# Prefix product in two column ranges, with roots and output tables moved to GpSimd, in a conditioned sequence layer on eight cores

## The chip, the cores and the metric

One Trainium2 chip, all eight cores. Four sequences of 1024 tokens; two cores share a sequence, each computes 512 tokens of it. The metric is the time of one execution on the device in microseconds, that of the slowest core; lower is better.

## The reference

Everything is float32. For each sequence, with x of 1024 x 512 and a conditioning vector t of 512:

```python
mod = t @ Wm + bm                                  # six vectors of 512
y_mod = ln(y) * (1 + scale_a) + shift_a
Lam_bar = exp(Lam * dt); B_bar = ((Lam_bar - 1) / Lam)[:, None] * Bc     # 128 complex states
xs = scan(x_l = Lam_bar * x_(l-1) + B_bar @ u_l)   # along the tokens
a_y = 2 * real(xs @ Cc.T) + D_diag * u
y = y + gate_a * a_y
y_norm = ln(y) * (1 + scale_c) + shift_c           # scale_c, shift_c = t @ Wc + bc
y_mod = y_norm * (1 + scale_ff) + shift_ff
out = y + gate_ff * (gelu(y_mod @ W1 + b1) @ W2 + b2)
```

`ln` subtracts the mean over the 512 channels and divides by the square root of variance + 1e-5. The hidden width is 2048.

## The kernel before

Each core takes 512 tokens as four tiles of 128 (TILES = 4, HTILES = 2, so two halves of 256, HTOK), 512 channels as four chunks of 128 (KD = 4).

**The prefix.** The state of a sequence's second core at its first token depends on the first core's 512 tokens. Each core therefore loads these too ("prefix", four tiles, in reverse order), normalizes them, scales them by a parameter of the modulation A1, multiplies them with B (`pre_b_products`, L586, into banks 4 and 5) and sums the result over the tokens against a table of decay and angle (`pre_c`, `pre_s`; DVE, L1228 to L1240). The first core computes the same with a table of zeros. Then comes the core's own part: x is normalized, turned by TensorE (`turn_x`, L681), scaled and shifted into u1 (ScalarE, `own_input`, L924) and multiplied with B (`own_b_product`, L598, first call L693); VectorE rotates the product by an angle table, runs the recurrence with the real radius, rotates back with the output tables `out_c`, `out_s` (`real_states`, L1295), and TensorE multiplies with C and adds the skip term (`skip_product`, `c_product`, L706 to L720). VectorE adds the residual and takes y's statistics (`residual`, L1322, first half L1357 to L1364), normalizes y, and TensorE turns it (`turn_y`, L729).

**The feed-forward part** follows in 48 steps in an order written out in SCHEDULE: W1's product with the operands split in a high and a low part (L768, L769, L777), gelu on ScalarE, W2's product (L574 to L576). The high parts of weights are made by ScalarE (L854), W1's low parts by GpSimd (`split_w1`, L539), W2's by VectorE (L1384).

**Order of the work.** Each engine executes its instructions in the order in which the program lists them; semaphores order the engines among themselves. A helper `then` waits for its own instruction, `side` does not, `settle` (VectorE) waits for all so far. All loads stand in SyncE's queue (L391 to L431): the small table, four prefix tiles, the spread conditioning vector, A1's weights, B, x, the weights of S1 and of the gate GA, C, four blocks of the feed-forward modulations, then W1 and W2 by groups of 1 MB.

**Modulations** (`mod_rows`, L608, and `a1_rows`, L617): t, spread over 32 columns (`cond`), is the stationary operand and the weights stream; ScalarE copies the rows (`ff_rows`), TensorE turns them, VectorE sums the strips (`a1_sums`, L1149; `strip_sums`, L1144). A1 is needed ahead of the prefix product, S1 ahead of u1, GA for C and the skip term.

**TensorE** (L659 to L702): 56 transposes of the identity matrix that no one reads (BEFORE_DATA), prefix tiles 2 and 3, A1's rows, prefix tile 0, A1's turn, tile 1, the prefix product over all 512 columns for each chunk with S1's rows between its last two matmuls, S1's turn, x's four tiles, GA's rows, the own product.

**VectorE** (L1110 to L1242): exp(log_step), statistics of four prefix tiles, their reciprocal deviations by a Newton chain of nine instructions (`rsqrt`, L1058), normalization of tiles 2 and 3 (ScalarE: 0 and 1), the sine and cosine series on a grid of 32 columns, statistics of x, again `rsqrt`, normalization of x's tiles 0 and 1 (ScalarE: 2 and 3), the decay (`tensor_tensor_scan`, L1196), near and far prefix tables, S1's sums, sums of the prefix, and between them the output tables from two products that ScalarE made (L921, L922).

**GpSimd** (L472 to L568): the angle, reduced in turns and spread over the grid (L484 to L503), six products and sums for the angle tables cos and sin of 128 x 256 (L506 to L511), the gain (L514 to L523), the sums of the tables (L526 to L536). Then, and here the order matters:

```python
pool.wait_ge(minus_im_ready, 1)
split_w1(0)
for i in range(HTILES):
    pool.wait_ge(y_moments_ready, i + 1)
    ...  # deviation of y's tile i, by a power of -0.5
pool.wait_ge(y_normed, HTILES)
for f in range(1, W1_BEFORE_INPUT):
    split_w1(f)
```

**ScalarE** (L885 to L933): a table load, the exponential for the radius (argument reduction, a polynomial of seven terms, L888 to L890), normalizations, the copies of the rows, the prefix's u (L909), the far products of the tables, u1.

## Time and profile before

| | us |
|---|---|
| median of three timed runs | 163.02 |
| the three runs | 163.02, 146.76, 164.03 |
| the profiled execution | 146.96 |
| its span, first to last instruction, slowest core (7) | 145.2 |
| spans of all eight cores | 144.0 to 145.2 |
| TensorE busy in the span | 137.4 (95%) |
| VectorE / ScalarE / GpSimd busy | 98.4 / 74.0 / 44.0 |

The profile is of one execution and shows core 7, the slowest. Times inside it count from the start of the span. PE is TensorE's matmul, PEld its weight load, DVE VectorE, ACT ScalarE, POOL GpSimd, SP SyncE; a q behind a name is the engine's queue of DMA issues. A float32 matmul that is not split by the program stands as two records, a transpose as one. The granted clock is 0.997 to 1.000 of full on all cores.

### The profile page before, as it was taken

To read this page: it belongs to the slowest core of one execution; us is meant where nothing else is said; L and a number is where in the kernel's file an instruction comes from. 1 tells how busy PE (TensorE), PEld (TensorE's weight loads), DVE (VectorE), ACT (ScalarE), POOL (GpSimd) and SP (SyncE) were. 2 spreads that over 40 slices of the span, in tenths; PEclk is the share of its full clock that TensorE was granted. 3 is DMA by queue.
4 is the path that set the end of the run, shared out by engine and by line. 5 is a ranking of instruction groups with operands and counts; after the bars stand their busy time and mean duration, and the time that the engine had idled before them with its cause. 6 is when DMAs were issued, how large, how long until landed. Compare 5 with 4: busy or idle time off the path is not lost.

```text
span 145.2 us, 2411 instructions; the slowest of 8 cores (144.0 to 145.2 us)
## 1 busy us (share of the span) xinstructions
PE 137.4 (95%) x858; PEld 114.4 (79%) x858; DVE 98.4 (68%) x263; ACT 74.0 (51%) x161; POOL 44.0 (30%) x77
## 2 busy tenths in 40 slices
PE   2998899999997999999999999999999999999992
PEld 2995444688325989989989999899899989989981
DVE  1889888989776799999998953835322117464292
ACT  4197708979215987778744546732322323432500
POOL 3271592400065396454333340000000029600000
PEclk9999999999999999999999999999999999999998
DMA  7799999999999999697006500000000140001204
GB/s 123 205 308 288 358 325 340 331 321 337 302 390 318 323 312 272 191 233 280 2 0 114 179 0 0 0 5 0 0 0 1 14 63 2 0 0 73 76 0 145
DMA packets 6540, 22.61 MB, mean 156 GB/s; under 512 B 768, under 2 KB 2304, under 8 KB 4736
## 3 DMA queue, kind: packets, MB, share of 16 engines
q1 hardware_dynamic: 6384, 22.32, 50.5%
q8 instruction: 7, 0.11, 0.3%
q10 hardware_dynamic: 144, 0.13, 0.3%
q14 instruction: 5, 0.04, 0.1%
HBM read 21.40 MB, written 1.05 MB: 155 GB/s over the span
## 4 chain that ended last, share of the span: by engine, by line
PE 66%; DMA 19%; SPq 7%; POOL 1%; ACT 1%; DVE 1%; issue 1%; DVEq 0%; POOLq 0%
DMA w_raw<-h_w 19%; PE bank L768 11%; PE bank L574 11%; PE bank L575 11%; PE bank L576 11%; PE bank L769 11%; PE bank L777 10%; SPq L382 3%; SPq L398 2%; SPq L393 1%; PE bank L732 1%; POOL w_lo L470 1%; ACT w_hi L854 0%; POOL rstd L551 0%; ACT u_hi L860 0%
## 5 line engine op out<-in xcount | busy, mean ns | idle before, releaser
L1035 DVE TENSOR_TENSOR h_lo<-bank,h_hi 128x256 fp32r<-128x256 f32 x30 | 12.6, 421 | 30.7 <-ACT h_hi L854 30.7
L768 PE MATMUL bank<-u_hi,w_hi 128*128 128x256 f32 x128 | 32.3, 285 | 0.6 <-ACT u_hi L860 0.5
L470 POOL TENSOR_TENSOR w_lo<-w_raw,w_hi 128x512 fp32r<-128x512 f32 x16 | 21.8, 1370 | 34.4 <-ACT w_hi L854 33.6
L769 PE MATMUL bank<-u_hi,w_lo 128*128 128x256 f32 x128 | 32.0, 283 | 0.0
L768 PEld LDWEIGHTS bank<-u_hi,w_hi 128*128 128x128 f32 x128 | 24.3, 190 | 2.5 <-issue 0.9
L769 PEld LDWEIGHTS bank<-u_hi,w_lo 128*128 128x128 f32 x128 | 24.4, 191 | 1.1
L854 ACT ACTIVATE h_hi<-bank 128x256 fp32r<-128x256 f32 x30 | 11.5, 384 | 26.4 <-PE bank L576 26.1
L574 PE MATMUL bank<-w_hi,h_hi 128*128 128x512 f32 x60 | 23.7, 395 | 0.0
L575 PE MATMUL bank<-w_lo,h_hi 128*128 128x512 f32 x60 | 23.7, 395 | 0.0
L576 PE MATMUL bank<-w_hi,h_lo 128*128 128x512 f32 x60 | 23.3, 389 | 0.0
L989 ACT ACTIVATE bank<-bank,small 128x256 f32<-128x256 f32 x32 | 14.3, 446 | 16.7 <-PE bank L777 16.6
L777 PE MATMUL bank<-u_lo,w_hi 128*128 128x256 f32 x128 | 20.4, 283 | 0.0
L854 ACT ACTIVATE w_hi<-w_raw 128x512 fp32r<-128x512 f32 x32 | 18.5, 624 | 2.9 <-DMA w_raw<-h_w 2.9
L777 PEld LDWEIGHTS bank<-u_lo,w_hi 128*128 128x128 f32 x128 | 17.6, 192 | 0.0
L1035 DVE TENSOR_TENSOR w_lo<-w_raw,w_hi 128x512 fp32r<-128x512 f32 x16 | 15.3, 966 | 0.4
L576 PEld LDWEIGHTS bank<-w_hi,h_lo 128*128 128x128 f32 x60 | 11.3, 188 | 2.6
L574 PEld LDWEIGHTS bank<-w_hi,h_hi 128*128 128x128 f32 x60 | 11.4, 190 | 1.5
L575 PEld LDWEIGHTS bank<-w_lo,h_hi 128*128 128x128 f32 x60 | 11.4, 190 | 1.3
L661 PE MATMUL bank<-small 128*128 128x128 f32 x56 | 8.8, 336 | 2.8 <-DMA small<-h_small 2.8
L464 POOL TENSOR_TENSOR row_b<-ff_row,row_b 128x512 f32<-128x512 f32 x1 | 1.3, 1286 | 33.3 <-DMA ff_row<-ff_gate_row 33.3
L661 PEld LDWEIGHTS bank<-small 128*128 128x128 f32 x56 | 8.6, 179 | 2.8 <-DMA small<-h_small 2.8
L593 PE MATMUL bank<-pre_u,b_raw 128*128 128x512 f32 x16 | 7.4, 603 | 0.7 <-ACT pre_u L857 0.7
(190 smaller groups left out, 201.6 us busy)
## 6 DMA issues: line engine op xcount, KB each, us to landing
mod_w<-h_mod SPq DMA_DIRECT2D x7, 1024.0 KB, 20.4
w_raw<-h_w SPq DMA_DIRECT2D x7, 1024.0 KB, 16.7
prefix<-h_prefix SPq DMA_DIRECT2D x4, 256.0 KB, 4.8
x<-h_x SPq DMA_DIRECT2D x4, 256.0 KB, 11.6
w_raw<-h_w SPq DMA_DIRECT2D x1, 768.0 KB, 30.2
out_y<-x SPq DMA_DIRECT2D x3, 256.0 KB, 2.0
b_raw<-h_b SPq DMA_DIRECT2D x1, 512.0 KB, 10.0
c_nat<-h_c SPq DMA_DIRECT2D x1, 512.0 KB, 17.8
```

Of the source, the lines that this page charges most:

```text
L470: return nc.gpsimd.tensor_tensor(o, a, b, ALU.subtract)
L574: nc.tensor.matmul(dst, w_hi, v_hi, start=first, stop=False)
L575: nc.tensor.matmul(dst, w_hi, v_lo, start=False, stop=False)
L576: return nc.tensor.matmul(dst, w_lo, v_hi, start=False, stop=last)
L593: last = nc.tensor.matmul(bank[PRE_B[c]][:], b_raw[:, k, c], pre_u[:, k], start=(k == 0), stop=(k == KD - 1))
L661: nc.tensor.transpose(bank[A1_BANKS[0][1]][:, tile(n % KD)], unit, unit)
L768: nc.tensor.matmul(hidden(step), w1_hi[g][:, k, part], u_hi[:, k, tokens(step)], start=(j == 0), stop=False)
L769: nc.tensor.matmul(hidden(step), w1_lo[g][:, k, part], u_hi[:, k, tokens(step)], start=False, stop=False)
L777: last = nc.tensor.matmul(hidden(step), w1_hi[g][:, k, part], u_lo[:, k, tokens(step)], start=False, stop=(j == KD - 1))
L854: return nc.scalar.activation(o, a, ACT.Copy)
L989: nc.scalar.activation(hidden(step), hidden(step), ACT.Gelu_apprx_tanh, bias=small[:, SM_B1 + f:SM_B1 + f + 1]).then_inc(gelu_done, 1)
L1035: return nc.vector.tensor_tensor(o, a, b, op)
```

## The change

- The prefix's u and its product with B are computed in two ranges of 256 columns, tiles 0 and 1 first, tiles 2 and 3 second; three of the first range's four chunks stand ahead of the second tiles' turns, the fourth behind them. The turned tiles go to banks 6, 7 and 0, 1. S1's rows follow the product, S1's turn follows x's first two tiles.
- The loads of prefix tiles 2 and 3 stand behind A1's weights and B. The load of `cond` is gone; ScalarE spreads four columns of the small table.
- VectorE's Newton chain is kept for prefix tiles 0 and 1. The deviations of prefix tiles 2 and 3 (one column each) and of x (four columns in one instruction, behind the angle tables) are made by GpSimd with a power. VectorE normalizes prefix tiles 0, 2, 3 and x's tiles 0, 1, 3, ScalarE prefix tile 1 and x's tile 2. The grid's turns are computed by VectorE instead of GpSimd.
- The output tables are made by six GpSimd instructions; two of ScalarE and two of VectorE go.
- GpSimd makes both deviations of y ahead of W1's low parts 0 and 1, which follow without a wait for y's normalization.
- ScalarE's polynomial has its last three terms and the radius behind the first range of u. BEFORE_DATA is 38 instead of 56. The last four records of the own product stand behind the turn of y's tile 1.

```diff
         C_BANK = 6
-        BEFORE_DATA = 56
+        BEFORE_DATA = 38
         A1_BANKS, S1_BANKS, GATE_BANKS = ((0, 1), (2, 3)), (6, 7), (6, 7)
-        PRE_ON_VECTOR, X_ON_VECTOR, X_ON_SCALAR = range(HTILES, TILES), range(HTILES), range(HTILES, TILES)
+        X_ON_VECTOR, X_ON_SCALAR = (0, 1, 3), (2,)
+        PRE_TURN_BANKS = (6, 0)
...
-                sp.dma_start(prefix[:, i], prefix_in[i]).then_inc(prefix_loaded[i], 16)
-            sp.dma_start(cond[:], cond_in).then_inc(cond_loaded, 16)
+            for i in range(HTILES):
+                load_prefix(i)
             load_mod(A1)
             sp.dma_start(b_raw[:], b_in).then_inc(b_loaded, 16)
+            for i in range(HTILES, TILES):
+                load_prefix(i)
             for i in range(TILES):
                 sp.dma_start(x[:, i], x_in[i]).then_inc(x_loaded[i], 16)
...
+            nc.gpsimd.tensor_scalar(c(6), angle, turn, c(5), ALU.mult, ALU.subtract).then_inc(turn_parts_ready, 1)
...
+            def root(tiles):
+                count = tiles.stop - tiles.start
+                raised = newton[:, 0, TILES:TILES + count]
+                ts(raised, moments[:, tiles, 1], EPS, None, ALU.add)
+                return nc.gpsimd.tensor_tensor(rstd[:, tiles], raised, exponent[:, 0:count], ALU.pow)
+            for n in range(HTILES):
+                pool.wait_ge(pre_moments_ready, n + 1)
+                if n:
+                    pool.wait_ge(pre_root_ready, n)
+                i = TILES + HTILES + n
+                root(slice(i, i + 1)).then_inc(pre_root_ready, 1)
             pool.wait_ge(series_ready, 1)
             side(mul(as_grid(cos[:]), coarse(2), fine(2)))
...
             add(sin[:], sin[:], part_s[:]).then_inc(angle_tables_ready, 1)
+            pool.wait_ge(pre_root_ready, HTILES)
+            pool.wait_ge(own_moments_ready, 1)
+            root(slice(0, TILES)).then_inc(own_root_ready, 1)
             pool.wait_ge(radius_ready, 1)
...
             then(nc.gpsimd.tensor_scalar(MINUS_SUM_S, c(34), -1.0, None, ALU.mult, ALU.bypass))
...
+            pool.wait_ge(gain_ready, 1)
+            side(nc.gpsimd.tensor_scalar(part_c[:], sin[:], GAIN_IM, None, ALU.mult, ALU.bypass))
+            then(nc.gpsimd.tensor_scalar(out_c[:], cos[:], GAIN_RE, None, ALU.mult, ALU.bypass))
+            side(sub(out_c[:], out_c[:], part_c[:]))
+            side(nc.gpsimd.tensor_scalar(part_s[:], cos[:], GAIN_IM, None, ALU.mult, ALU.bypass))
+            then(nc.gpsimd.tensor_scalar(out_s[:], sin[:], GAIN_RE, None, ALU.mult, ALU.bypass))
+            add(out_s[:], out_s[:], part_s[:]).then_inc(out_table_ready, 1)
...
-            pool.wait_ge(minus_im_ready, 1)
-            split_w1(0)
             for i in range(HTILES):
                 pool.wait_ge(y_moments_ready, i + 1)
-                raised = newton[:, 0, TILES + i:TILES + i + 1]
-                ts(raised, moments[:, 2 * TILES + i, 1:2], EPS, None, ALU.add)
-                nc.gpsimd.tensor_tensor(rstd[:, 2 * TILES + i:2 * TILES + i + 1], raised, exponent, ALU.pow)\
-                    .then_inc(y_root_ready, 1)
-            pool.wait_ge(y_normed, HTILES)
-            for f in range(1, W1_BEFORE_INPUT):
+                if i:
+                    pool.wait_ge(y_root_ready, i)
+                else:
+                    pool.wait_ge(own_root_ready, 1)
+                root(slice(2 * TILES + i, 2 * TILES + i + 1)).then_inc(y_root_ready, 1)
+            for f in range(W1_BEFORE_INPUT):
                 split_w1(f)
...
+            def pre_b_products(h, k):
+                pe.wait_ge(pre_u_ready, h * KD + k + 1)
                 for c in range(2):
-                    if (k, c) == (KD - 1, 1):
-                        pe.wait_ge(pre_u_ready, KD)
-                        mod_rows(S1, S1_BANKS[0], s1_rows_done)
-                    pe.wait_ge(pre_u_ready, max(k, c) + 1)
-                    last = nc.tensor.matmul(bank[PRE_B[c]][:], b_raw[:, k, c], pre_u[:, k],
+                    last = nc.tensor.matmul(bank[PRE_B[c]][:, half(h)], b_raw[:, k, c], pre_u[:, k, half(h)],
                                             start=(k == 0), stop=(k == KD - 1))
-                    if k == KD - 1:
+                    if (h, k) == (HALVES - 1, KD - 1):
                         last.then_inc(pre_b_done, 1)
...
-            pe.wait_ge(cond_loaded, 16)
-            for n, i in enumerate(PRE_ON_VECTOR):
-                pe.wait_ge(pre_late_normed, n + 1)
-                turn(pre_bank, prefix, i, pre_turned)
+            pe.wait_ge(pre_normed, 1)
+            turn_prefix(0)
+            pe.wait_ge(pre_scalar_normed, 1)
+            turn_prefix(1)
+            pe.wait_ge(cond_spread, 1)
             for n in range(2):
                 a1_rows(n)
-            pe.wait_ge(pre_normed, 1)
-            turn(pre_bank, prefix, 0, pre_turned)
-            a1_turn(0)
+            for n in range(2):
+                a1_turn(n)
+            pe.wait_ge(b_loaded, 16)
+            for k in range(KD - 1):
+                pre_b_products(0, k)
             pe.wait_ge(pre_normed, 2)
+            turn_prefix(HTILES)
+            pe.wait_ge(pre_normed, 3)
+            turn_prefix(HTILES + 1)
+            pre_b_products(0, KD - 1)
             for k in range(KD):
-                nc.tensor.transpose(pre_bank(k)[:, tile(1)], prefix[:, 1, tile(k)], unit).then_inc(pre_last_turned, 1)
-            a1_turn(1)
-            pe.wait_ge(b_loaded, 16)
-            for k in range(KD):
-                pre_b_products(k)
-            pe.wait_ge(a1_ready, 2)
-            pe.wait_ge(s1_rows_copied, 1)
-            turn_rows(S1_BANKS[1], s1_cols_turned)
+                pre_b_products(1, k)
+            mod_rows(S1, S1_BANKS[0], s1_rows_done)
...
+                turn_x(X_ON_VECTOR[n])
+            pe.wait_ge(s1_rows_copied, 1)
+            turn_rows(S1_BANKS[1], s1_cols_turned)
+            pe.wait_ge(x_normed, 1)
+            turn_x(X_ON_SCALAR[0])
+            pe.wait_ge(x_late_normed, HTILES + 1)
+            turn_x(X_ON_VECTOR[HTILES])
...
             ff_modulations(range(1, KD))
             turn_y(0)
-            own_b_product(1, 1, range(KD // 2, KD - 1))
             ff_turn()
             turn_y(1)
-            own_b_product(1, 1, range(KD - 1, KD))
+            own_b_product(1, 1, range(KD // 2, KD))
...
             act.wait_ge(small_loaded, 16)
+            copy(cond[:], small[:, SM_T:SM_T + KD].unsqueeze(2).to_broadcast([P, KD, STRIP])).then_inc(cond_spread, 1)
...
-            polynomial(c(22), RATE, 6, 0)
-            exponential(RADIUS, c(21), c(22), col_i[:, 1:2]).then_inc(radius_ready, 1)
+            polynomial(c(22), RATE, 6, FIRST_TERMS)
...
-            for i in range(PRE_ON_VECTOR.start):
-                normalize(prefix, prefix, i, TILES + i).then_inc(pre_normed, 1)
+            normalize(prefix, prefix, 1, TILES + 1).then_inc(pre_scalar_normed, 1)
...
+            pre_input(0)
+            polynomial(c(22), RATE, FIRST_TERMS - 1, 0)
+            exponential(RADIUS, c(21), c(22), col_i[:, 1:2]).then_inc(radius_ready, 1)
+            pre_input(1)
             act.wait_ge(own_rstd_ready, 1)
-            for i in X_ON_SCALAR:
-                normalize(y, x, i, i).then_inc(x_normed, 1)
+            normalize(y, x, X_ON_SCALAR[0], X_ON_SCALAR[0]).then_inc(x_normed, 1)
             act.wait_ge(a1_cols_turned, 2)
             act.wait_ge(s1_rows_done, 1)
             copy(ff_rows[:], bank[S1_BANKS[0]][:]).then_inc(s1_rows_copied, 1)
...
-            act.wait_ge(angle_tables_ready, 2)
-            scaled(part_c[:], sin[:], GAIN_IM).then_inc(gain_scaled, 1)
-            scaled(part_s[:], cos[:], GAIN_IM).then_inc(gain_scaled, 1)
...
+            pre = slice(TILES, TILES + HTILES)
+            for i in range(HTILES):
+                prefix_stats(i)
...
-            for i in PRE_ON_VECTOR:
-                normalize(prefix, prefix, i, TILES + i).then_inc(pre_late_normed, 1)
+            normalize(prefix, prefix, 0, TILES).then_inc(pre_normed, 1)
...
+            dve.wait_ge(turn_parts_ready, 1)
+            n, turns, square, sn, cs = (grid[:, j] for j in range(5))
+            then(ts(square, n, c(5), ROUND, ALU.mult, ALU.add))
+            then(ts(square, square, ROUND, None, ALU.subtract, ALU.bypass))
+            then(stt(turns, n, c(5), square, ALU.mult, ALU.subtract))
+            then(stt(turns, n, c(6), turns, ALU.mult, ALU.add))
...
+            series(range(4))
             a1_sums(0)
+            settle()
+            series(range(4, len(TWICE_COS_TERMS) - 2))
+            a1_sums(1)
+            settle()
+            for i in range(HTILES, TILES):
+                prefix_stats(i)
+                settle()
+                nc.vector.bn_aggr(moments[:, TILES + i], stats[:, TILES + i]).then_inc(pre_moments_ready, 1)
             side(ts(cs, cs, TWICE_COS_TERMS[0], None, ALU.add, ALU.bypass))
...
             ts(grid[:, 2], sn, -2.0, 1.0, ALU.mult, ALU.add).then_inc(series_ready, 1)
...
-            a1_sums(1)
+            for n, i in enumerate(range(HTILES, TILES)):
+                dve.wait_ge(pre_moments_ready, n + 1)
+                dve.wait_ge(pre_root_ready, n + 1)
+                normalize(prefix, prefix, i, TILES + i).then_inc(pre_normed, 1)
...
-            rsqrt(own)
-            shifts(own).then_inc(own_rstd_ready, 1)
-            for i in X_ON_VECTOR:
-                normalize(y, x, i, i).then_inc(x_late_normed, 1)
+            nc.vector.bn_aggr(moments[:, TILES - 1], stats[:, TILES - 1]).then_inc(own_moments_ready, 1)
...
             dve.wait_ge(radius_ready, 1)
             dve.wait_ge(ones_set, 1)
             side(nc.vector.tensor_tensor_scan(decay[:], RADIUS.to_broadcast([P, HTOK]),
                                               ones[:, 0:1].to_broadcast([P, HTOK]), second_core, ALU.mult, ALU.mult))
             settle()
+            dve.wait_ge(own_moments_ready, 1)
+            dve.wait_ge(own_root_ready, 1)
+            shifts(own).then_inc(own_rstd_ready, 1)
+            for i in X_ON_VECTOR[:HTILES]:
+                normalize(y, x, i, i).then_inc(x_late_normed, 1)
...
+            for i in X_ON_VECTOR[HTILES:]:
+                normalize(y, x, i, i).then_inc(x_late_normed, 1)
...
             side(stt(pre_c[:, far], pre_c[:, near], SPAN_C, pre_c[:, far], ALU.mult, ALU.subtract))
-            dve.wait_ge(far_products_ready, 2)
-            stt(pre_s[:, far], pre_s[:, near], SPAN_C, pre_s[:, far], ALU.mult, ALU.add).then_inc(prefix_table_ready, 1)
             dve.wait_ge(s1_cols_turned, 1)
             strip_sums(S1, S1_BANKS[1])
             add(params(S1), mods(S1), bias(S1)).then_inc(s1_ready, 1)
             add(u1[:, :, HTOK], mods(S1), bias(S1)).then_inc(s1_ready, 1)
+            dve.wait_ge(far_products_ready, 2)
+            stt(pre_s[:, far], pre_s[:, near], SPAN_C, pre_s[:, far], ALU.mult, ALU.add).then_inc(prefix_table_ready, 1)
...
-                if part == 0:
-                    dve.wait_ge(gain_scaled, 1)
-                    side(stt(out_c[:], cos[:], GAIN_RE, part_c[:], ALU.mult, ALU.subtract))
-                    dve.wait_ge(gain_scaled, 2)
-                    stt(out_s[:], sin[:], GAIN_RE, part_s[:], ALU.mult, ALU.add).then_inc(out_table_ready, 1)
```

The functions `as_grid`, `root` and `prefix_stats` named there are the existing helper for a 16 x 16 view, the sum with 1e-5 and the power of -0.5 on GpSimd, and one tile's load wait with its statistics.

## Rows read from the trace of the kernel before

**Rows 1.** Busy time of each engine by stretch, core 7; columns as in the head line.

```profile
core 7: us, PE busy (x) PEld busy (x) DVE busy (x) ACT busy (x) POOL busy (x), PEclk, DMA share, GB/s
...
16.00:47.00 31.00, 29.69 (x157) 16.93 (x157) 25.76 (x88) 18.42 (x39) 12.27 (x33) 1.00 1.00 335
47.00:142.00 95.00, 94.94 (x608) 86.14 (x609) 60.71 (x117) 46.84 (x104) 26.29 (x17) 1.00 0.29 82
```

**Rows 2.** The chain that ended last: start us, us, what; around y.

```profile
12.35 27.92 DMA w_raw<-h_w
...
41.07 1.29 POOL w_lo L470
42.74 0.58 POOL rstd L551
43.42 0.56 DVE x L1050
```

**Rows 3.** Timeline of TensorE and ScalarE: start us, us, engine, line, what.

```profile
2.79 8.79 PE L661 MATMUL bank<-small 128*128 128x128 f32 x56 [2.79 <-DMA small<-h_small]
...
13.07 1.07 PE L623 MATMUL bank<-mod_w,cond 128*32 128x256 f32 x16
...
16.30 6.25 PE L593 MATMUL bank<-pre_u,b_raw 128*128 128x512 f32 x14 [0.70 <-ACT pre_u L857]
...
26.50 1.02 ACT L860 ACTIVATE u<-bank,par 128x256 f32<-128x256 f32 x2 [0.20 <-DVE u L1035]
...
27.71 2.00 PE L603 MATMUL bank<-u,b_raw 128*128 128x257 f32 x8
...
46.97 0.36 PE L768 MATMUL bank<-u_hi,w_hi 128*128 128x256 f32 x1 [0.55 <-ACT u_hi L860]
```

**Rows 4.** Timeline of VectorE.

```profile
5.65 1.28 DVE L1127 BATCH_NORM_STATS2 stats<-prefix 128x6 f32<-128x512 f32 x2
...
8.20 0.69 DVE L1127 BATCH_NORM_STATS2 stats<-prefix 128x6 f32<-128x512 f32 x1 [0.27 <-DMA prefix<-h_prefix]
...
11.29 0.18 DVE L1047 SCALAR_TENSOR_TENSOR shift_ln<-moments,rstd 128x4 f32<-128x4 f32 x1
...
13.25 1.32 DVE L1047 SCALAR_TENSOR_TENSOR grid<-grid 128x32 f32<-128x32 f32 x11
...
16.71 2.46 DVE L1184 BATCH_NORM_STATS2 stats<-x 128x6 f32<-128x512 f32 x4
...
21.86 1.01 DVE L1050 TENSOR_SCALAR y<-x,moments,rstd 128x512 f32<-128x512 f32 x2
...
35.31 0.42 DVE L1035 TENSOR_TENSOR z<-out_c,z 128x256 f32<-128x256 f32 x1
...
42.34 0.18 DVE L1360 BATCH_NORM_AGGREGATE moments<-stats 128x2 f32<-128x6 f32 x1
...
44.50 0.55 DVE L1050 TENSOR_SCALAR x<-y,moments,rstd 128x512 f32<-128x512 f32 x1 [0.54 <-POOL rstd L551]
```

**Rows 5.** Timeline of GpSimd: the first table product, y's second power.

```profile
16.16 0.62 POOL L464 TENSOR_TENSOR cos<-grid 128x256 f32<-128x256 f32 x1 [4.71 <-DVE grid L1050]
...
43.60 0.80 POOL L551 TENSOR_TENSOR rstd<-newton 128x1 f32<-128x1 f32 x1
```

**Rows 6.** Timeline of VectorE and GpSimd around 80 us.

```profile
79.70 0.16 DVE L1035 TENSOR_TENSOR newton<-rstd 128x2 f32<-128x2 f32 x1
...
80.61 1.29 POOL L470 TENSOR_TENSOR w_lo<-w_raw,w_hi 128x512 fp32r<-128x512 f32 x1 [1.52 <-ACT w_hi L854]
80.77 1.15 DVE L1035 TENSOR_TENSOR newton<-rstd 128x2 f32<-128x2 f32 x1
```

**Rows 7.** The load of A1's weights: its size and us from issue (3.50) to landing.

```profile
mod_w<-h_mod SPq DMA_DIRECT2D x1, 1024.0 KB, 8.9
```

**Rows 8.** TensorE's transposes of the identity matrix in two stretches; PE busy (count).

```profile
5.00:6.00 1.00, 1.00 (x6) 1.00 (x5) 1.00 1.13 313
8.00:9.00 1.00, 1.00 (x11) 1.00 (x10) 1.00 0.90 287
```

112 lines of the change are left out of this document (50 added, 62 removed).

## Prediction

> **What bounds the kernel now.** I read the stretches first. From 47 to 142 us TensorE is busy 94.94 of 95.00 us [rows 1]: the feed-forward part is full, the change touches none of its instructions, and so the end moves only as far as its first matmul moves, which starts at 46.97 [rows 3]. From 16 to 47 us TensorE is busy 29.69 of 31 us with the DMA engines full beside it (share 1.00) [rows 1]. So two things could hold the first 47 us: TensorE's order of work, and the load order.
>
> The chain of waits (second view) names a load first: W1's first part, issued at 12.35, lands at 40.27. GpSimd takes its low part at 41.07 for 1.29 us, and only then come the reciprocal deviation of y's tile 0 (42.74) and VectorE's normalization (43.42) [rows 2]. GpSimd is in order: the deviations stand behind a W1 block that they don't need. The timelines (third to fifth view) then show the path ahead of that: the prefix is normalized behind the shift at 11.29, its product with B runs 16.30 to 22.5 and again behind S1's rows, x is turned, and the own product with B starts at 27.71, when ScalarE has written two chunks of u1 from 26.50 on [rows 3, 4]. From there to the first residual TensorE has no gap that counts, so a shift at 27.71 is carried on.
>
> The terms below are therefore: g, by how much the own product starts earlier, and h, what the reordering around y's deviations adds.
>
> **Edits that I cost at nothing.** The conditioning vector is spread by ScalarE out of the small table instead of being loaded (64 KB less on full DMA engines, 0.2 us at 335 GB/s [rows 1]); ScalarE waits for GpSimd at that time. ScalarE's polynomial for the radius is cut in two, the second half behind the first range of u: the radius comes at some 16.5 us, and its first user, VectorE's scan, stands behind x's statistics, later than 20 us; without that cover each microsecond would count in full. The six instructions of the output tables go to GpSimd, which before was idle until the W1 block at 41.07 [rows 2] once its small sums were done. The nearest rows are its products of 128x256 at 0.62 [rows 5]: 4 to 5 us in all, done by about 32, where the first state product reads them at 35.31 less g [rows 4]. That cover of some 3 us also holds delays of GpSimd's queue; if it were gone, what is over would delay the states one for one. VectorE drops two 128x256 instructions there, but it waits for TensorE's own product anyway.
>
> **g, step by step, TensorE's side.** Fillers: 38 of the 56 transposes stay, at 6 per us first and 11 per us later [rows 8], ending at about 8.5 instead of 11.6 [rows 3]. Prefix tiles 0 and 1: their statistics end at 5.65 + 1.28 = 6.93, those of all four at 8.20 + 0.69 = 8.89, and the shift followed 2.4 us behind, at 11.29 [rows 4]. With two tiles that is about 9.3, and the tiles are normalized by 9.8 (VectorE) and 10.3 (ScalarE). The A1 weights (issue 3.50, 8.9 to landing, so 12.4 [rows 7]) are moved ahead of two prefix tiles and lose the small load: 0.56 MB less in front, 1.7 to 2.3 us earlier, some 10.4. Their rows take 1.07 [rows 3]; with copies and turns the first sums can be had at 12.5. VectorE has by then done four new grid instructions and eight of the series' (11 took 1.32 [rows 4]), about 12.0, so it is not late. First parameters 12.9, first u at 13.3, and the prefix product starts at 13.4 instead of 16.30 [rows 3].
>
> That lead of 2.9 us is not kept, because tiles 2 and 3 now come later. Fourteen records of the product took 6.25, 0.45 each, so all of it is 7.1 [rows 3]; three of eight shares, 2.7 us, run until 16.1. VectorE meanwhile: second sums 13.5, then statistics and aggregation of tiles 2 and 3 at 0.9 each, 15.4, then the last five grid instructions, 16.2, tile 2 normalized 16.7. Tile 3 would be at 17.2, but GpSimd is released for its table products (six, the first 0.62 [rows 5]) about when tile 3 could start; whether VectorE then waits is priced below at 0 to 0.6, and I take 0.5: 17.7. TensorE turns tile 3 at 17.8 to 18.2, has 5/8 of 7.1 = 4.5 us of product left, 22.7, then S1's rows (1.0, as A1's at 13.07 [rows 3]), five turns of 0.45 and the gate's rows (1.0): 27.0. By TensorE alone g is 0.7, and 1.05 without the wait on tile 3.
>
> **g, VectorE's side.** x's statistics (2.46 [rows 4]) now start at 17.7 instead of 16.71: 20.1, moments 20.6. Before, VectorE made the reciprocal deviations itself and normalized at 21.86 [rows 4]. Now GpSimd does, behind the angle tables: released at 16.6, they took 3.8 us, plus 0.5 if tile 3 cuts in, 20.9. This new wait holds GpSimd's queue too: gain, table sums, output tables stand behind it, with the 3 us named above. The power of one column took 0.58 and 0.80 [rows 2, 5]; four columns aren't in the trace. Bounds: no more than one column (0.6), or four times one (2.3 to 3.2). I take 0.8, since a fixed part dominates at one column, and add 0.2 for the sum ahead and 0.6 for VectorE's scan, which wants SBUF at that moment: 22.6. Shift, x tiles 0 and 1 (1.01 for two [rows 4]): 23.8. Near tables 0.9, x tile 3 0.5, far table and S1's sums 0.9: 26.1. ScalarE's u1 then starts at 26.2 instead of 26.50, the own product needs two chunks (1.02 [rows 3]): 27.2. So VectorE's side ends last: g = 27.71 - 27.2 = 0.5, with bounds +1.05 (the TensorE side without any wait) and -1.9 (a power of 3.2 us).
>
> **h, y's deviations.** With g apart: moments of tile 1 end at 42.52 [rows 4]. GpSimd is no longer behind W1, so its second deviation, which was ready at 43.60 + 0.80 = 44.40 [rows 5], comes at about 43.75. That is 0.65 us of gain, and W1's low part 0 now follows at once, where before GpSimd waited for both normalizations. The second normalization (0.55, at 44.50 [rows 4]) would then start beside a GpSimd instruction of 1.29. What does that do? Row: at 80.77 a VectorE product of 128x2 with two inputs in SBUF took 1.15 us, because GpSimd's w_lo had begun at 80.61 and ended at 81.90 [rows 6]; the same instruction took 0.16 at 79.70. The normalization has one tensor input, but at 1.01 for two of 512 columns it is quicker than the statistics over as many (0.69 for one) [rows 4], so it runs in a faster mode, which may take more of the memory's ports. Bounds for the wait: 0 and 1.15. I take 1.05, nearest to that row: GpSimd starts its next instruction without a gap, VectorE 0.1 us after a release (43.31 to 43.42 in the chain [rows 2]), so GpSimd is first.
>
> The Trainium skill ("SBUF — State Buffer", section on the two separate sides) says that VectorE and GpSimd share a port pair as an exclusive lock, held for the whole instruction, and that VectorE wants it also for one-input instructions in a two-port mode. The row at 80.77 agrees for two inputs; for the normalization no run here shows it. By that rule h is the value below; without it, the clean rival's.
>
> Blocked, the second normalization ends at 45.4, against 45.05 before. TensorE is free by then (before, another turn stood in front for 0.3 us), turns y at 45.5, and puts the four remaining records of the own product behind the turn instead of around it, which u_hi's way through ScalarE covers: first feed-forward matmul at 46.9 instead of 46.97. h = +0.1. If W1's loads were late they would undo this, but part 0 is there at 40.27 and GpSimd has its low part by 45.1.
>
> **Sum.** 146.96 (the profiled execution; its span is 145.2, so 1.8 lie around it) - 0.5 - 0.1 = 146.4 us. The profiled execution stands 0.1% above the lowest of the three timed runs (146.76) and 10% below their median (163.02; the third is 164.03). I forecast for an execution like the profiled one; nothing in this profile explains the other level.
>
> **Rivals.**
> *Clean gain (chance 0.27).* Neither the prefix's tile 3 nor y's tile 1 waits for GpSimd, and the four-column power is ready under the scan: g = 1.05, h = 0.6 (the deviation is 0.65 earlier, and the turn of the modulations comes last in its place). 146.96 - 1.65 = 145.3. For it: two-port blocking is shown only for two inputs. Against: the timing of both collisions is exact.
> *The four-column power is long (chance 0.18), the slower side.* If the power costs by the column, 0.58 x 4 = 2.3 or more, x's deviations come at 24.1 to 24.9 instead of 22.6. It decides from about 23.1 on, where g reaches 0: x's tiles, the near tables, S1's sums all stand behind it on VectorE. g = -1.0 to -1.8, h = 0.1: 147.9 to 148.7, taken as 148.1. For it: GpSimd's time rises from 0.2 for plain to 0.6 for power at one column. Against: a large fixed part is likely.
> *TensorE's clock falls (chance 0.12).* The transposes run at 6 per us, then at 11 [rows 8]: 1.2 and then 2.4 GHz, though the granted clock reads 1.00 in both. With 18 fewer fillers TensorE is idle from 8.5 to 10, and works about half of the time until 13.4. Fallen back, the 2.7 us of product until 16.1 would take 5.4, and the turns behind it double: the own product at about 28.9, 147.9 in all. Against: before, the gap of 0.5 us between the fillers' end and the prefix turns, and the wait of 0.7 us ahead of 16.30 [rows 3], left the pace alone.
> *The loads hold it (chance 0.05).* With the modulations and W1 landing as before, no stage can be ahead of them by more than some 1 to 2 us, so the clean gain would stop at about 146.0.
>
> **How the numbers follow.** The forecast has 0.38: 146.4, its own range 145.9 to 147.0. The clean gain and the power rival reach 145.3 and 148.1; with their spread the range is 144.9 to 148.3. A measurement of this kernel tells about 2% from no change, 2.9 us: faster needs 144.0, below even the clean gain, 0.05; slower needs 149.9, a power of the longest kind together with a fallen clock, 0.05; within, 0.90.
>
> **What would show it.** In the changed profile: the prefix product starting near 13.4 with a gap of 1 to 2 us after its first range; GpSimd's power of four columns (0.6 to 1.0 right, over 2 wrong); u1's first chunk near 26.2 and the own product near 27.2; the second normalization of y taking 1.3 to 1.6 us beside w_lo (0.55 would prove the clean rival); the first feed-forward matmul at 46.3 to 46.4. Transposes of the prefix at 0.2 us each would show the clock. A first feed-forward matmul before 45 or after 48 would prove the sum wrong.

## The result, and the profile of the changed kernel

The changed kernel takes 146.52 us (median of 20 runs, 146.20 to 146.97). Its ratio to the kernel before is 0.9962 with a 95% interval of 0.9949 to 0.9975, so it is 0.6 us quicker, and by the 2% measure the two are the same. Executions at a lower granted clock (13 of the 20 of the kernel before, at 162.8 to 165.4 us; its other seven took 146.8 to 147.5) are left out here and below, except in b_fill38, and where every execution had some cores at a lower clock (a_wait, b_tail, a_tables, a_newton) the mean span of cores 0 to 3, which had the full one, is compared. The profiled execution took 146.44 us with a span of 144.6 us; 146.4 had been forecast. That the total agrees says little about its terms: two of them missed, in opposite directions.

The stretches of the profile after (busy time of each engine), cut at the same event as [rows 1], the first feed-forward matmul:

```profile
core 5: us, PE busy (x) PEld busy (x) DVE busy (x) ACT busy (x) POOL busy (x), PEclk, DMA share, GB/s
...
16.00:46.33 30.33, 29.59 (x173) 18.90 (x172) 26.85 (x84) 17.15 (x39) 20.78 (x43) 1.00 0.99 335
46.33:142.00 95.67, 95.37 (x611) 86.38 (x610) 61.05 (x118) 46.89 (x104) 26.33 (x17) 1.00 0.28 82
```

As before, TensorE is full in both stretches. New is GpSimd: 20.78 us busy from 16 us to the feed-forward part, against 12.27 in [rows 1]. The feed-forward part is unchanged and starts 0.64 us earlier than in [rows 3].

The chain that ended last (start us, us, what), from the start to the feed-forward part:

```profile
0.72 2.62 DMA small<-h_small
...
10.34 1.20 PE bank L604 x8
11.54 0.61 PE bank L641 x8
13.98 0.71 DVE stats L1150
15.28 0.58 POOL rstd L509
16.34 0.57 POOL rstd L509
17.00 0.77 DVE prefix L1074
17.82 0.66 PE bank L604 x4
18.48 4.32 PE bank L611 x20
...
42.72 0.58 POOL rstd L509
43.40 1.43 DVE x L1074
44.87 0.66 PE bank L755 x4
```

W1's load, which carried the chain of [rows 2] for 27.92 us, is gone from it. The chain now runs through the computation from the small table on. On all eight cores the prefix product starts 10.76 to 10.87 us behind the landing of that table, which comes at 2.70 to 3.39 us; before, the distance was 12.57 to 13.71. At 43.40 the chain goes through an instruction of 1.43 us that took 0.56 in [rows 2].

TensorE's and ScalarE's timeline (answers to [rows 3]; the gap ahead and its releaser in brackets):

```profile
3.39 6.82 PE L679 MATMUL bank<-small 128*128 128x128 f32 x38 [3.39 <-DMA small<-h_small]
10.34 1.20 PE L604 MATMUL bank<-small,prefix 128*128 128x128 f32 x8
11.47 1.07 PE L641 MATMUL bank<-mod_w,cond 128*32 128x256 f32 x16
...
14.16 2.83 PE L611 MATMUL bank<-pre_u,b_raw 128*128 128x256 f32 x12 [0.68 <-ACT pre_u L879]
16.90 0.66 PE L604 MATMUL bank<-small,prefix 128*128 128x128 f32 x4
17.82 0.66 PE L604 MATMUL bank<-small,prefix 128*128 128x128 f32 x4 [0.27 <-DVE prefix L1074]
18.31 4.48 PE L611 MATMUL bank<-pre_u,b_raw 128*128 128x256 f32 x20
...
25.92 1.93 ACT L882 ACTIVATE u<-bank,par 128x256 f32<-128x256 f32 x4 [0.60 <-DVE u L1059]
...
27.05 2.00 PE L621 MATMUL bank<-u,b_raw 128*128 128x257 f32 x8
...
46.33 0.36 PE L790 MATMUL bank<-u_hi,w_hi 128*128 128x256 f32 x1
```

The prefix product starts at 14.16 instead of 16.30, but the second half of the prefix has to be turned behind its first range, so that the own product gains only 0.66 us (27.05 against 27.71).

VectorE's timeline (answers to [rows 4]):

```profile
16.30 0.54 DVE L1074 TENSOR_SCALAR prefix<-prefix,moments,rstd 128x512 f32<-128x512 f32 x1
17.00 0.76 DVE L1074 TENSOR_SCALAR prefix<-prefix,moments,rstd 128x512 f32<-128x512 f32 x1 [0.16 <-POOL rstd L509]
17.69 2.46 DVE L1222 BATCH_NORM_STATS2 stats<-x 128x6 f32<-128x512 f32 x4
...
22.45 0.99 DVE L1074 TENSOR_SCALAR y<-x,moments,rstd 128x512 f32<-128x512 f32 x2
...
32.43 1.30 DVE L1059 TENSOR_TENSOR z<-z 128x256 f32<-128x256 f32 x2
...
42.03 0.53 DVE L1074 TENSOR_SCALAR x<-y,moments,rstd 128x512 f32<-128x512 f32 x1
43.40 1.42 DVE L1074 TENSOR_SCALAR x<-y,moments,rstd 128x512 f32<-128x512 f32 x1 [0.84 <-POOL rstd L509]
```

And GpSimd's (answers to [rows 5]):

```profile
16.86 0.62 POOL L472 TENSOR_TENSOR cos<-grid 128x256 f32<-128x256 f32 x1
...
21.19 1.05 POOL L509 TENSOR_TENSOR rstd<-newton 128x4 f32<-128x4 f32 x1
...
32.67 0.77 POOL L475 TENSOR_TENSOR out_s<-out_s,part_s 128x256 f32<-128x256 f32 x1
...
42.72 0.57 POOL L509 TENSOR_TENSOR rstd<-newton 128x1 f32<-128x1 f32 x1
43.26 2.69 POOL L478 TENSOR_TENSOR w_lo<-w_raw,w_hi 128x512 fp32r<-128x512 f32 x2
```

GpSimd's low parts start at 43.26, VectorE's second normalization at 43.40. It ends at 44.82, 0.2 us behind the first of the two low parts (half of 2.69 us, to about 44.6). It is the sight of [rows 6], now on an instruction with one tensor input.

**Eight cores, not one.** The page shows the slowest core alone: core 7 before, core 5 after. Reading the same rows on all eight (medians of the start times, us) gives another picture of where the 0.6 us come from:

| kernel | prefix product | own product | C product | second normalization, duration | first feed-forward matmul |
|---|---|---|---|---|---|
| before | 16.20 | 27.61 | 37.05 | 43.78, 0.55 | 46.37 |
| before, core 7 | 16.30 | 27.71 | 37.15 | 44.50, 0.55 | 46.97 |
| after | 13.79 | 26.69 | 36.28 | 43.03, 1.42 | 45.97 |
| after, core 5 | 14.16 | 27.05 | 36.66 | 43.40, 1.42 | 46.33 |

The own product gains 0.92, the C product 0.77, the feed-forward part 0.40 in the median. So from the C product on 0.4 us are lost on an ordinary core: core by core, the feed-forward part follows the C product by 9.67 to 9.69 us, and before by 9.29 to 9.30 on seven cores (the medians of the table give 9.69 and 9.32). Core 7 of before was not ordinary: it took 9.82. On it alone W1's first part came late; ScalarE could split it at 40.29, on the others at 38.48 to 39.48. Core 1 of the kernel before shows the ordinary case (GpSimd, then VectorE):

```profile
39.77 1.27 POOL L470 TENSOR_TENSOR w_lo<-w_raw,w_hi 128x512 fp32r<-128x512 f32 x1 [12.55 <-ACT w_hi L854]
...
43.23 0.57 POOL L551 TENSOR_TENSOR rstd<-newton 128x1 f32<-128x1 f32 x1
```
```profile
42.54 0.53 DVE L1050 TENSOR_SCALAR x<-y,moments,rstd 128x512 f32<-128x512 f32 x1
43.91 0.55 DVE L1050 TENSOR_SCALAR x<-y,moments,rstd 128x512 f32<-128x512 f32 x1 [0.84 <-POOL rstd L551]
```

There the low part is done at 41.04. The moments of y's tile 0 are ready at 40.91, so its deviation waits 0.1 us, but the first normalization stands behind VectorE's own work until 42.54. The moments of tile 1 come only at 42.62, and GpSimd waits for them. On core 6, the second latest, the low part ends at 41.54 and the first normalization waits 0.28 us, and the feed-forward part still follows the C product by 9.29. On seven cores, then, the low part costs nothing, and the new order of the deviations has nothing to gain.

### The profile page after: what moved, and what is told of

It reads as the page before. It is cut to its first block, busy times and chain, and to the rows that moved or that the text cites. A ratio compares the mean times of both kernels' runs of the same rounds, so it can differ in the third digit from the quotient of the medians.

```text
span 144.6 us, 2412 instructions; the slowest of 8 cores (143.9 to 144.6 us)
## 1 busy us (share of the span) xinstructions
PE 136.7 (94%) x856; PEld 115.2 (80%) x856; DVE 99.3 (69%) x258; ACT 73.7 (51%) x163; POOL 51.6 (36%) x83
## 3 DMA queue, kind: packets, MB, share of 16 engines
HBM read 21.34 MB, written 1.05 MB: 155 GB/s over the span
## 4 chain that ended last, share of the span: by engine, by line
PE 83%; DVE 9%; POOL 2%; DMA 2%; issue 1%; ACT 1%; DVEq 0%; POOLq 0%
PE bank L595 11%; PE bank L790 11%; PE bank L596 11%; PE bank L597 11%; PE bank L791 11%; PE bank L799 10%; PE bank L621 5%; PE bank L611 3%; PE bank L741 3%; DMA small<-h_small 2%; DVE col L1074 2%; PE bank L631 1%; DVE stats L1150 1%; PE bank L703 1%; PE bank L604 1%
## 5 line engine op out<-in xcount | busy, mean ns | idle before, releaser
L679 PE MATMUL bank<-small 128*128 128x128 f32 x38 | 6.8, 365 | 3.4 <-DMA small<-h_small 3.4
L679 PEld LDWEIGHTS bank<-small 128*128 128x128 f32 x38 | 6.6, 197 | 3.4 <-DMA small<-h_small 3.4
L611 PE MATMUL bank<-pre_u,b_raw 128*128 128x256 f32 x32 | 7.3, 381 | 0.7 <-ACT pre_u L879 0.7
## 6 DMA issues: line engine op xcount, KB each, us to landing
w_raw<-h_w SPq DMA_DIRECT2D x7, 1024.0 KB, 16.5
```

Source lines behind the costliest of these rows:

```text
L611: last = nc.tensor.matmul(bank[PRE_B[c]][:, half(h)], b_raw[:, k, c], pre_u[:, k, half(h)], start=(k == 0), stop=(k == KD - 1))
L679: nc.tensor.transpose(bank[A1_BANKS[0][1]][:, tile(n % KD)], unit, unit)
```

## The experiments

Two theories of the last part (h) stood against each other after this reading. Theory A: the new order costs an ordinary core some 0.4 us, by GpSimd's low part blocking VectorE's normalization, and gains only where W1 lands late. Theory B: the order gains what the chain of [rows 2] showed, and the 0.4 us come from elsewhere, the output tables for instance.

**a_wait: the changed kernel with GpSimd's wait for y's normalization put back.**

```diff
+            pool.wait_ge(y_normed, HTILES)
             for f in range(W1_BEFORE_INPUT):
                 split_w1(f)
```

> The changed kernel with one wait put back: GpSimd takes W1's low part 0 only when both first tiles of y are normalized, as before; the deviations still stand ahead of it. Theory (the port lock): the second normalization of y takes 0.55 us again instead of 1.42, the first feed-forward matmul of the median core comes at 45.4 to 45.5 instead of 45.96, and the time is 0.4 to 0.5 us lower than the changed kernel's, ratio to the kernel before 0.993. Rival (the low part of W1 is then late): the normalization is short but the first feed-forward matmul doesn't move or comes later, ratio 0.996 or above.

Mean span of cores 0 to 3: 144.13 us, ratio to the kernel before 0.9953 [0.9938, 0.9969], above the 0.993 that was expected and below the rival's 0.996. The second normalization takes 0.55 us, and on each of these cores the feed-forward part follows the C product by 9.27 to 9.30, as on the ordinary cores of before.

**b_tail: the kernel before with the new tail alone** (both deviations first, no wait, then both low parts).

```diff
-            pool.wait_ge(minus_im_ready, 1)
-            split_w1(0)
...
-            pool.wait_ge(y_normed, HTILES)
-            for f in range(1, W1_BEFORE_INPUT):
+            for f in range(W1_BEFORE_INPUT):
                 split_w1(f)
```

> The kernel before with nothing but the changed GpSimd tail: both deviations of y first, then W1's low parts 0 and 1 without a wait. My forecast had h = +0.1 us, read from core 7. Theory now (seven of eight cores had W1's first part at 38.5 to 39.5 us and their deviations were on time): the edit alone gives nothing back and costs the lock, first feed-forward matmul at 46.7 to 46.8 in the median core instead of 46.37, ratio 1.000 to 1.003. Rival (the forecast's h holds in all cores): ratio 0.996 to 0.999.

145.17 us against 144.81, ratio 1.0025 [1.0006, 1.0044]. Alone, this edit makes the kernel slower. The feed-forward part follows the C product by 9.58 us, 0.28 more than before; it starts at 47.08 and not at 46.7 to 46.8, because in this profile the prefix product already starts 0.4 us later than in the one of before. GpSimd and VectorE on core 0 (two engines of the timeline):

```profile
44.10 2.68 POOL L470 TENSOR_TENSOR w_lo<-w_raw,w_hi 128x512 fp32r<-128x512 f32 x2
```
```profile
44.24 1.42 DVE L1047 TENSOR_SCALAR x<-y,moments,rstd 128x512 f32<-128x512 f32 x1 [0.83 <-POOL rstd L549]
```

With the block in a kernel that has none of the other edits, and without it once the wait is back, the block is shown to be the cause of the 1.42 us. Its price is 0.28 us here and 0.38 in the changed kernel. The other 0.1 us lies inside the C product, which takes 3.78 us in the changed kernel and 3.70 here and before. In a_tables (next) it takes 3.70 too, and the feed-forward part follows by 9.60.

**a_tables: the output tables back on ScalarE and VectorE**, as before.

```diff
-            side(nc.gpsimd.tensor_scalar(part_c[:], sin[:], GAIN_IM, None, ALU.mult, ALU.bypass))
...
+            scaled(part_c[:], sin[:], GAIN_IM).then_inc(gain_scaled, 1)
+            scaled(part_s[:], cos[:], GAIN_IM).then_inc(gain_scaled, 1)
```

> The changed kernel with the output tables again made by ScalarE's two products and VectorE's two instructions, in their places of before. Theory: the gain is ready only at 25.9 us in the changed kernel, ScalarE waits for it ahead of u1, u1 starts 0.9 us later (26.8) and VectorE gets 0.9 us more; the dual-input sums of VectorE at 30.3 and 32.4 us go back from 0.49, 0.41 and 1.30 to 0.16, 0.16 and 0.76. In sum the first feed-forward matmul comes 0.6 to 1.0 us later, ratio 1.000 to 1.004. Rival (the lock by GpSimd's tables costs as much as they save): no change, 0.996.

144.78 us, ratio 0.9998 [0.9981, 1.0014]: the whole gain is gone. ScalarE makes the two products right ahead of u1, which starts at 26.45 on core 0, behind `part_c` at 25.64 (0.51) and `part_s` at 26.05 (0.49); it waited 0.59 us for GpSimd's gain ahead of them. The own product starts at 27.55 (before 27.61), and the C product 9.45 later. After, that distance is 9.59, before 9.44. So 0.15 us is what the tables on GpSimd cost VectorE (32.43 in the rows after: 1.30 for two sums that took 0.76 before), and against the earlier u1 it is cheap.

**a_newton: x's deviations by VectorE's Newton chain**, in place of GpSimd's power over four columns.

```diff
-            root(slice(0, TILES)).then_inc(own_root_ready, 1)
...
+            rsqrt(own)
             shifts(own).then_inc(own_rstd_ready, 1)
```

> The changed kernel with x's reciprocal deviations again by VectorE's Newton chain, followed at once by the shift and the normalization of x's tiles 0 and 1; GpSimd's four-column power is gone. Theory: GpSimd's power hides behind VectorE's own small work and scan, so that giving VectorE the nine instructions (2.0 us) back delays the near tables and S1's sums by 1.2 to 1.5 us, ratio 1.003 to 1.006. Rival (x's normalization was the bound and comes no later by VectorE alone, 22.8 against 22.4): first feed-forward matmul within 0.3 us of the changed kernel's, ratio 0.995 to 0.998.

145.67 us, ratio 1.0060 [1.0045, 1.0074]. x is normalized earlier (22.06 on core 0), but the decay, the tables and S1's sums stand behind nine more instructions, and the own product starts at 28.16. In the changed kernel the decay's scan fills the wait for GpSimd.

**a_again: the changed kernel itself**, as the measure of a_w1first, a_fill56 and a_fill12 beside it.

> The changed kernel as it is, on the chip of the other kernels of this series, so that they can be compared with it core by core. All theories: ratio to the kernel before 0.995 to 0.9975, first feed-forward matmul 45.9 to 46.1 in the median core, second normalization of y 1.4 us.

146.50 us, ratio 0.9965 [0.9952, 0.9978]; own product 26.78, feed-forward 46.06. By the measure of a_wait, the mean span of cores 0 to 3, the ratio is 0.9967 [0.9953, 0.9980].

**a_w1first: the changed kernel with GpSimd's tail exactly as before** (W1's low part 0, the deviations, the wait, low part 1).

```diff
+            pool.wait_ge(minus_im_ready, 1)
+            split_w1(0)
             for i in range(HTILES):
                 pool.wait_ge(y_moments_ready, i + 1)
...
+            pool.wait_ge(y_normed, HTILES)
-            for f in range(W1_BEFORE_INPUT):
+            for f in range(1, W1_BEFORE_INPUT):
```

> The changed kernel with GpSimd's tail exactly as before: W1's low part 0, then y's two deviations, then the wait for both normalizations, then low part 1. Theory (the tail of before was good in cores whose W1 part lands by 39.5): second normalization 0.55, first feed-forward matmul 0.35 to 0.45 earlier than the changed kernel's in such cores, equal to the kernel with the wait; a core whose W1 part lands at 40.3 loses up to 0.7 of it, and sets the span if there is one. Rival (my forecast's view, the W1 block holds the deviations): no core is faster than in the changed kernel.

146.34 us, ratio 0.9962 [0.9948, 0.9976]. Here both sides of the order are seen in one execution. Six cores have the feed-forward part at 45.27 to 45.62. Core 0 has it at 46.23, and core 1 (ScalarE, then GpSimd) at 46.62, and that one sets the span:

```profile
40.08 0.63 ACT L879 ACTIVATE w_hi<-w_raw 128x512 fp32r<-128x512 f32 x1 [2.88 <-DMA w_raw<-h_w]
```
```profile
40.85 1.28 POOL L478 TENSOR_TENSOR w_lo<-w_raw,w_hi 128x512 fp32r<-128x512 f32 x1 [7.35 <-ACT w_hi L879]
42.22 0.22 POOL L466 TENSOR_SCALAR newton<-moments 128x1 f32<-128x1 f32 x1
42.53 0.58 POOL L509 TENSOR_TENSOR rstd<-newton 128x1 f32<-128x1 f32 x1
```

The feed-forward part follows the C product by 10.11 us on core 0 and 9.91 on core 1, against 9.27 to 9.32 on the six. So W1's late part costs them 0.8 and 0.6 us; another 0.5 us of core 1's delay lies ahead of it (own product at 27.11, on the others at 26.38 to 26.71) and has nothing to do with W1. That is core 7 of the kernel before again: a load that is late on one core or two costs the whole chip, because the metric is the slowest. By the mean span of cores 0 to 3 this kernel is at 0.9942 [0.9928, 0.9956], beside the 0.9967 of a_again: the ordinary core gains, the slowest does not. The new order takes that dependence away from every core and pays for it with the block on every core; in the slowest core's time the two nearly cancel.

**a_fill56 and a_fill12: the number of unread transposes**, 38 in the changed kernel.

```diff
-        BEFORE_DATA = 38
+        BEFORE_DATA = 56
```

> The changed kernel with 56 filler transposes instead of 38. Theory: TensorE reaches prefix tile 0 1.5 to 2 us later (about 12 instead of 10.1), A1's sums and with them VectorE's statistics of tiles 2 and 3 move by as much, and the first feed-forward matmul by 1.0 to 1.6: ratio 1.003 to 1.008. Rival (the start has slack, since A1's weights and tile 3 set it): less than 0.4 us, ratio 0.996 to 0.999.

148.12 us, ratio 1.0073 [1.0057, 1.0088]. With 56, as before, they run from 3.38 to 12.65 on core 0, and the prefix turn behind them starts at 12.48 (the end of a matmul is modelled, so the rows overlap a little); feed-forward at 47.13 (median).

```diff
-        BEFORE_DATA = 38
+        BEFORE_DATA = 12
```

> The changed kernel with 12 filler transposes; TensorE then idles from about 5 us to 10. Theory A (the fillers are what lets the clock rise ahead of the prefix product): prefix turns at 0.15 to 0.2 us each and the first twelve records of the product at 0.4 us instead of 0.24, first feed-forward matmul 0.8 to 2 us later, ratio 1.002 to 1.010. Theory B (the clock doesn't matter there, TensorE waits for VectorE anyway): durations slow but the first feed-forward matmul within 0.3 us, ratio 0.995 to 0.998.

148.86 us, ratio 1.0108 [1.0079, 1.0137]. TensorE on core 3:

```profile
10.32 1.97 PE L604 MATMUL bank<-small,prefix 128*128 128x128 f32 x8 [4.12 <-DVE prefix L1074]
12.22 1.94 PE L641 MATMUL bank<-mod_w,cond 128*32 128x256 f32 x16
...
15.89 4.69 PE L611 MATMUL bank<-pre_u,b_raw 128*128 128x256 f32 x12 [0.54 <-ACT pre_u L879]
```

After an idle 4.12 us the eight turns take 1.97 instead of 1.20, A1's rows 1.94 instead of 1.07, and on this core even the product still runs at a pace of 4.69 for what took 2.83. So this is the clock, at its lower level of 1.2 GHz. Core 0 runs at the same pace (1.94 for A1's rows, 4.77 for the product), and there the granted clock (third from the end) shows it:

```profile
12.00:16.00 4.00, 3.46 (x21) 1.53 (x22) 1.77 (x12) 1.80 (x5) 0.00 (x0) 0.50 1.02 313
```

The Trainium skill ("TensorE: Matmul & The Clock Gate", Part 1) has an idle TensorE go back to half its rate, and these rows agree. On the other six cores A1's rows are slow too (1.78 to 1.94 us) and the product takes 2.83 again, but starts at 14.89 to 15.38, where a_again has 13.58 to 14.06. The unread transposes are needed; 38 of them end within 1.2 us of the first real work on all cores of the profile after.

**a_loads: all four prefix tiles loaded ahead of A1's weights**, as before.

```diff
-            for i in range(HTILES):
+            for i in range(TILES):
                 load_prefix(i)
             load_mod(A1)
```

> The changed kernel with the loads of all four prefix tiles ahead of A1's weights, as before; the order of the engines' work stays. Theory (the start of the prefix product is set by A1's weights): A1's rows 1 to 1.6 us later, the prefix product at 14.9 to 15.4 instead of 13.8, and as tile 3's statistics stand behind A1's sums on VectorE the own product 0.8 to 1.4 later: ratio 1.001 to 1.006. Rival (tile 3 has slack against A1): own product within 0.4 us, ratio 0.996 to 0.999.

The profiled execution took 147.45 us, the only one of four below 162. Its feed-forward part starts at 46.81 (median), 0.84 later than after, and its own product 0.85 later. On core 6 A1's rows wait 1.46 us for the weights, to 12.41. With the old order of the loads g is 0.07 us: the split into two ranges gains only if A1's weights come ahead of what the second range needs.

**a_wait2: a_wait again**, on another chip.

> The changed kernel with the wait for both normalizations of y put back ahead of W1's low part 0, again, on another chip. Theory: first feed-forward matmul 45.6 to 45.7 in the median core against 45.97 and 46.06 in the two profiles of the changed kernel, no core held by a late W1 part, ratio to the kernel before 0.993 to 0.9955. Rival (the slowest core's other jitter hides it): 0.9960 or above.

Four of five executions took 146.09 to 146.55 us. The rows are plain: VectorE, GpSimd and TensorE on core 3 (three engines of the timeline):

```profile
43.11 0.55 DVE L1075 TENSOR_SCALAR x<-y,moments,rstd 128x512 f32<-128x512 f32 x1 [0.84 <-POOL rstd L509]
```
```profile
43.74 2.51 POOL L478 TENSOR_TENSOR w_lo<-w_raw,w_hi 128x512 fp32r<-128x512 f32 x2 [0.73 <-DVE x L1075]
```
```profile
45.66 0.36 PE L791 MATMUL bank<-u_hi,w_hi 128*128 128x256 f32 x1
```

The feed-forward part starts at 45.50 in the median, 9.30 behind the C product, 0.47 before the changed kernel's. The low parts start 0.7 us later than in the changed kernel and end 0.5 us later (medians), and nothing waits for them.

**a_stats: a_wait with the statistics of prefix tile 2 ahead of A1's sums**, an attempt to close the gap behind the first range.

```diff
             series(range(4))
+            prefix_stats(HTILES)
+            settle()
+            nc.vector.bn_aggr(moments[:, TILES + HTILES], stats[:, TILES + HTILES]).then_inc(pre_moments_ready, 1)
             a1_sums(0)
```

> The kernel with the wait, and on top VectorE takes the statistics of prefix tile 2 ahead of A1's first sums, where it stood idle for 0.41 us. Theory: A1's sums and the prefix product start 0.25 to 0.3 later, tile 3 is normalized 0.4 to 0.8 earlier, and the own product comes 0.1 to 0.3 earlier: ratio 0.0005 to 0.002 below the kernel with the wait. Rival: the product's later start costs what tile 3 gains, no difference.

The expectation failed: 147.80 to 148.43 us in four of seven executions. VectorE waits for the tile's load, which lands at about 13.2, and A1's sums stand behind it. On core 0:

```profile
13.24 0.69 DVE L1151 BATCH_NORM_STATS2 stats<-prefix 128x6 f32<-128x512 f32 x1 [1.00 <-DMA prefix<-h_prefix]
```

So the prefix product starts 1.2 us later (14.98, median). And on cores 0, 3 and 5 the clock fell behind that gap: the same twelve records took 4.51 us, against 2.83 on the other five. The stretch 16 to 20 of core 0 and of core 1 (granted clock third from the end):

```profile
16.00:20.00 4.00, 4.00 (x15) 3.22 (x15) 3.79 (x9) 1.69 (x6) 3.84 (x7) 0.64 1.01 338
```
```profile
16.00:20.00 4.00, 4.00 (x24) 3.54 (x23) 3.79 (x10) 2.85 (x9) 3.92 (x7) 1.00 1.01 349
```

On those three cores the own product starts near 29 instead of 27.1 to 27.5. Once started, the other five cores do reach the own product 0.6 us sooner (12.3 us behind the prefix product, in a_wait2 12.9), but the later start costs twice that. A wait for a load at the head of an in-order queue cost its length, and then the clock on top.

**b_fill38: the kernel before with 38 unread transposes.**

```diff
-        BEFORE_DATA = 56
+        BEFORE_DATA = 38
```

> The kernel before with 38 filler transposes instead of 56 and nothing else. Theory: TensorE waits for the normalized prefix tiles in any case, the gap ahead of them grows from 0.5 to about 2 us and the pace stays at that of the upper clock: ratio 0.999 to 1.001. Rival (a gap of 2 us lets the clock fall): prefix turns and the first records of the product at twice their time, ratio 1.003 or above.

165.06 us against 164.05, ratio 1.0089 [1.0053, 1.0125]. Why it takes longer is not shown. By the time alone the rival (1.003 or above) would stand. Its mechanism does not: TensorE is idle for 1.90 to 2.87 us ahead of the prefix turns, and yet these take 1.06 to 1.07 and A1's rows 1.07, as before. The prefix product starts at 16.14, before at 16.20 (medians): in the old order of the loads the transposes were not what held it.

## Why the total was right and two of its terms were not

**g, TensorE's side: right in its course.** The prefix product was forecast at 13.4, on a core whose small table landed at 2.79; at the measured 10.8 us behind the landing this would be 13.6, and the median of the cores is 13.79. What ended last ahead of it was not A1's weights at 10.4 but the normalization and turn of the prefix, 10.34 to 11.54 on core 5. After the gap the rest of the product was to end at 22.7, and ends at 22.79, and the own product by TensorE alone was to start at 27.0, where 27.05 is measured on core 5. One step of it was misread: the transposes were to end at 8.5, but 18 fewer at 11 per us are 1.6 us off 11.6, so by [rows 8] about 9.9. They end at 8.7 to 10.2, so that the idle stretch of 1.5 us that the clock rival fears is 1.2 us at most.

**g, VectorE's side: too dear.** The forecast let it end last, at 27.2; it was TensorE's own order that ended last, as no wait stands ahead of the row at 27.05. Tile 3's normalization was to wait 0.5 us; it waits 0.16 for its power and takes 0.76 for 0.54, so 0.4, and ends at 17.76 (forecast 17.7). The four-column power was to be ready at 22.6 (its terms add up to 22.5) and is at 22.24: 1.05 us with the scan beside it, where 0.8 and 0.6 for the scan were set. u1 starts at 25.92, not 26.2. By core 5 against core 7 g is 0.66 (core 5's small table landed 0.6 us later than core 7's had); like for like, in the medians, it is 0.92. This is a step whose size was off: 0.5 for 0.9.

**The output tables: "costs nothing" was nearly right.** They end at 33.44, not at 32, and leave 1.75 us to the first reader at 35.19, not 3. They cost VectorE 0.15 us by the block, which the forecast had not named at this place.

**h: the wrong step.** The forecast read from the chain of [rows 2] that W1's low part held y's deviations, and set a gain of 0.65 us against the block of 1.05. The block was right (1.42 us, forecast 1.3 to 1.6; a wait of 0.87, forecast 1.05). The gain was not there: on seven of eight cores GpSimd is done with W1's first part before the moments of y's tile 1 are ready. The tail costs an ordinary core 0.4 us (from the C product to the feed-forward part 9.30 without it in a_wait, 9.68 with it; alone in the kernel before 0.28 us and a ratio of 1.0025), where the forecast had a gain of 0.1. Only on a core whose W1 lands as late as core 7's is h about what the forecast says. The Trainium skill ("SBUF — State Buffer", the section on the two separate sides), by whose rule the second normalization would be locked out, was borne out for a VectorE instruction with one tensor input.

**Sum.** In place of 0.5 + 0.1 stand, for the ordinary core, 0.92 - 0.15 - 0.37 = 0.40, and between the slowest cores of the two profiles 46.97 - 46.33 = 0.64; the runs say 0.56. Against the forecast g is 0.4 more, and the tables' block and h are 0.15 and 0.5 less: errors of opposite signs, most of which cancelled. That the total came out was luck to this extent.

**The base.** The forecast went by the profiled execution, 146.96 us, and set aside the median of the timed runs, 163.02, because nothing in its profile explained that level. This put at nothing whatever the change does to it. The changed kernel's 20 executions all stayed under 147.0, so the medians differ by 16.5 us. Whether the change did that is not shown; no run isolates it, and it stays open.

**The rivals.** The clean gain is refused by the 1.42 us; a_wait, which is its tail without the block, lies 0.1% below the changed kernel by the mean span of cores 0 to 3 (0.9953 beside 0.9967 of a_again), where the intervals overlap, and a_wait2 0.47 us by the rows. The long power is refused: four columns cost 1.05 us, one 0.57. The fallen clock did not come with 38 transposes and came with 12 (by its own terms its price, 147.9, should read about 148.1: the own product 1.2 us later, h 0.1). Of the loads, W1's and the modulations' hold nothing after; A1's place in the queue decides 0.85 us.

**What stays open.** Why W1's first part lands up to 1.8 us later on one core than on another, and why in a_stats the clock fell on three cores with a gap of 1.64 to 2.06 us, while it held on five with 1.50 to 2.13, and in b_fill38, ahead of the turns, with up to 2.87.

The version that beats both kernels is a_wait: the change with GpSimd's wait for y's normalization kept, which one line does. Against the kernel before this is measured (0.9953 [0.9938, 0.9969]); against the changed kernel, never run beside it on one chip, it rests on the rows and on executions of 146.09 to 146.55 beside 146.20 to 146.97.

## What to carry to other kernels

Read a wait of the chain on several cores before you price its removal: a late load may be that of one core, and an edit against it then pays in the slowest core only and costs on all others. Do not let GpSimd start a long SBUF instruction on the release that VectorE also waits for; a wait until VectorE is through cost nothing here and saved 0.4 us. Unread work for TensorE's clock should end just as the first real work is ready: 18 transposes more cost 1.6 us here, 26 fewer cost 2.4.

## What the runs showed of the hardware beyond what was expected

GpSimd's power over four columns takes 1.05 us and over one 0.57, so that only a part of it goes by the column; VectorE's scan (21.28, 0.75 us) ran beside the four, so 1.05 may hold some waiting. Its products of one column took 0.16 us each at 26.56 (three in 0.48) and 0.32 at 23.11 (four in 1.27); why they were stretched is not shown.

VectorE's normalization of 128x512 takes 1.42 us instead of 0.55 beside a GpSimd instruction of 1.3 that began first, and GpSimd's two low parts take 2.69 instead of 2.51 (a_wait2). It loses because GpSimd starts 0.14 us ahead of it, at 43.26 against 43.40, behind the same power.

The granted clock does not always tell of a slow TensorE: on core 3 of a_fill12 its mean over the execution is 1.000, while twelve records take 4.69 us instead of 2.83; on core 0 of the same execution the same pace shows as 0.50, and on core 0 of a_stats as 0.64.
